# Matching ids by 32-row matmuls, late masks through other banks, and a tail by batch tiles in a recommendation tower

**Profile.** The page is one execution under the profiler, slowest core; times in us unless marked ns, Lnnn a source line. Parts: engine busy times, 40 slices in busy tenths (PEclk is TensorE's granted clock), DMA queues, the critical chain, the costliest instruction groups (busy, mean ns, idle before and its releaser), DMA issues.

```text
span 68.0 us, 941 instructions
## 1 busy us (share of the span) xinstructions
PE 58.0 (85%) x274; PEld 34.6 (51%) x277; DVE 46.1 (68%) x105; ACT 37.1 (55%) x95; POOL 38.1 (56%) x44
## 2 busy tenths in 40 slices
PE   3999587745596997589999999989999999999980
PEld 1334133112132323245758486858888878988810
DVE  4859998885999998899999964129363056228220
ACT  0669699991939899999729830240340322031210
POOL 1476877868868868778678688687687000000000
PEclk9999999999999999999999999999999999999999
DMA  0699999999999999999999511011111000000000
GB/s 0 155 348 249 336 388 358 386 372 385 391 380 386 389 363 373 390 388 372 358 376 357 174 40 33 19 35 23 19 36 31 19 0 0 0 0 0 1 0 1
DMA packets 6361, 13.49 MB, mean 198 GB/s; under 512 B 1731, under 2 KB 2372, under 8 KB 6357
## 3 DMA queue, kind: packets, MB, share of 16 engines
q1 hardware_dynamic: 4690, 11.92, 49.7%
q0 software_dynamic: 1280, 1.31, 7.0%
q10 hardware_dynamic: 386, 0.21, 1.1%
HBM read 13.43 MB, written 0.00 MB: 197 GB/s over the span
## 4 chain that ended last, share of the span: by engine, by line
PE 51%; DMA 22%; ACT 17%; DVE 3%; issue 3%; SPq 1%; DVEq 0%
PE h_ps L506 29%; DMA tables_sb<-tables 22%; ACT onehot L316 6%; PE look_ps L521 5%; ACT tables_sb L341 3%; PE pair_ps L482 3%; ACT mask L320 3%; PE pair_ps L521 3%; PE turn_ps L521 3%; ACT left L348 2%; PE h_ps L426 2%; PE look_ps L450 2%; DVE masked L633 2%; ACT sums_t L328 1%; PE h_ps L408 1%
## 5 line engine op out<-in xcount | busy, mean ns | idle before, releaser
L281 POOL DMA_INDIRECT gathered<-large,gid_sb x40 | 37.9, 948 | 14.2 <-issue 11.9
L506 PE MATMUL h_ps<-z,w_sb 128*128 128x256 f32 (+2 forms) x96 | 24.4, 385 | 0.7 <-DVE z L676 0.3
L615 DVE TENSOR_REDUCE row_sums<-tables_sb 128x16 f32<-128x1024 f32 (+3 forms) x16 | 18.8, 1188 | 1.8 <-DMA tables_sb<-tables 1.5
L506 PEld LDWEIGHTS h_ps<-z,w_sb 128*128 128x128 f32 (+2 forms) x96 | 17.1, 190 | 4.4 <-issue 1.6
L316 ACT ACTIVATE onehot<-h_ps,consts_sb 128x1024 bf16<-128x1024 f32 (+1 forms) x15 | 15.6, 1088 | 3.5 <-PE h_ps L426 1.9
L676 DVE TENSOR_TENSOR z<-pair_ps,left 128x256 f32<-128x256 f32 (+1 forms) x12 | 4.9, 423 | 8.5 <-ACT left L348 7.4
L408 PE MATMUL h_ps<-zeros 128*128 128x512 bf16 x17 | 6.6, 387 | 3.1 <-ACT onehot L316 2.1
L426 PE MATMUL h_ps<-slot_query,row_w 128*128 128x512 bf16 x28 | 8.2, 379 | 0.0
L328 ACT ACTIVATE sums_t<-turn_ps 128x256 bf16<-128x256 f32 x8 | 2.9, 384 | 9.4 <-PE turn_ps L471 5.3
L348 ACT ACTIVATE left<-pair_ps 128x256 f32<-128x256 f32 x12 | 4.4, 389 | 5.3 <-PE pair_ps L482 5.2
L408 PE MATMUL turn_ps<-zeros 128*128 128x512 bf16 x18 | 5.7, 486 | 1.2 <-DVE zeros L695 1.2
(11 more groups left out here) (64 smaller groups left out, 57.4 us busy)
## 6 DMA issues: line engine op xcount, KB each, us to landing
tables_sb<-tables SPq DMA_DIRECT2D x6, 640.0 KB, 9.7
tables_sb<-tables SPq DMA_DIRECT2D x7, 512.0 KB, 8.4
w_sb<-w SPq DMA_DIRECT2D x6, 256.0 KB, 7.8
gathered<-large,gid_sb POOLq DMA_INDIRECT x40, 5.5
tables_sb<-tables SPq DMA_DIRECT2D x2, 320.0 KB, 9.1
w_sb<-w SPq DMA_DIRECT2D x1, 512.0 KB, 7.3
sel_sb<-selectors SPq DMA_DIRECT2D x2, 192.0 KB, 7.3
rid_sb<-row_ids SPq DMA_DIRECT2D x1, 256.0 KB, 2.9
```

Source lines behind the costliest of these rows:

```text
L281: pool.indirect_dma_start(out=gathered[:, t, n, :], out_offset=None, in_=large[n], in_offset=bass.IndirectOffsetOnAxis(ap=gid_sb[:, k:k + ...
L506: last = nc.tensor.matmul(h1_ps[:, m, cols], w1_sb[0:rows, c, m * P:(m + 1) * P], z[0:rows, c, cols], start=(n == 0), stop=(c == CHUNKS - ...
L615: step(nc.vector.tensor_reduce(row_sums[:, f0:f1, 0:blocks], tables_sb[:, a:b, :].rearrange("p (f c) d -> p f c d", c=blocks), op=ALU.add, ...
```

**Timings so far.**

| What | Before |
| --- | --- |
| median of 3 runs | 69.07 us |
| profiled execution, its own time | 69.87 us |
| its span | 68.0 us |
| TensorE busy | 58.0 us (85%) |
| VectorE busy | 46.1 us (68%) |
| ScalarE busy | 37.1 us (55%) |
| GpSimd busy | 38.1 us (56%) |
| DMA | 13.49 MB, mean 198 GB/s |
| chain that ended last | PE 51%, DMA 22%, ACT 17%, DVE 3% |

**Computes.**

```python
# 512 rows of the batch, 39 fields; tables of 1000, 1250, 12500 or 125000 rows of 64 floats
e = jnp.stack([tbl_f[ids[:, f]] for f in range(39)], axis=1)     # (512, 39, 64), a loop for short
s = jnp.sum(e, axis=-1)                                           # (512, 39)
z = s[:, ROW] * s[:, COL]                                         # the 741 pairs i < j
h = jnp.concatenate([z, dense_ctx], axis=1)                       # (512, 757)
h = jnp.maximum(h @ W_top1 + b_top1, 0.0)                         # (512, 512)
h = jnp.maximum(h @ W_top2 + b_top2, 0.0)                         # (512, 256)
y = h @ W_top3                                                    # (512, 1)
```

**Change tried.** Block digits come from the row ids, so the loads of `block_ids` and `block_w` (128 KB each) and four `slot_query` products go. One-hot matmuls contract over 32 rows. Masks of groups 4 to 7 are matched one by one in the pairs' banks, after the units. Groups and splits are cut differently, and the last chunk, both later layers included, goes by tiles of 128 for the second half of the batch.

```diff
-GROUP_SIZE = [4, 4, 4, 3, 4, 4, 2, 4]
+GROUP_SIZE = [4, 4, 4, 3, 4, 3, 3, 4]
-SPLITS = [(0, 2), (2, 4), (4, 6), (6, 7), (7, 8)]
+SPLITS = [(0, 2), (2, 3), (3, 4), (4, 5), (5, 6), (6, 7), (7, 8)]
-LATE_FIELDS = [(0, 5), (5, 7)]
+LATE_FIELDS = [(0, 3), (3, 7)]
-CHUNK_PAIRS = [105, 128, 128, 126, 128, 126]
+CHUNK_PAIRS = [105, 126, 128, 128, 128, 126]
...
+FIELDS = [("fields", f) for f in range(0, NS, 2)]
+UNITS = FIELDS[:6] + [("blocks", 0)] + FIELDS[6:9] + [("blocks", 2)] + FIELDS[9:]
+LATE_BLOCKS = [(4, 0), (5, 1), (6, 0), (7, 0)]
...
-            load(block_w_sb[0:B_ROWS, :], block_w, block_w_loaded)
...
-            act.dma_start(bid_sb[:, :], block_ids).then_inc(bid_loaded, 16)
...
-            for g in range(GROUPS):
-                make_row_weights(g)
+            for g in range(3):
+                make_weights(g)
...
+            for u in range(5):
+                evict_unit(u)
+                make_weights(u + 3)
+            for u in range(5, 15):
                 evict_unit(u)
             copy_sums(0, 0)
             copy_sums(0, 1)
-            evict_unit(15)
             copy_left(0)
             copy_left(1)
-            for u in range(16, 19):
-                evict_unit(u)
-            sum_large(0, NL)
+            evict_unit(15)
+            evict_unit(16)
+            for k in range(len(LATE_BLOCKS)):
+                evict_late_blocks(k)
+            sum_large(0, 7)
...
-            def unit(u, fill=1):
+            def unit(u, fill=2):
...
-                        last = nc.tensor.matmul(h1_ps[:, bank + n, :], row_w[:, g, :], slot_query[:, j + n, :],
-                                                start=True, stop=True)
+                        last = nc.tensor.matmul(h1_ps[:, bank + n, :], match_w[rows, g, 0:P], row_query[rows, :], start=True,
+                                                stop=True)
...
+            def late_blocks(k):
+
+                g, bank = LATE_BLOCKS[k]
+                if k < 2:
+                    pe.wait_ge(z_ready, k + 1)
+                else:
+                    pe.wait_ge(blocks_evicted, 1 if k == 2 else k)
+                match_blocks((g,), pair_ps[:, bank:bank + 1, :]).then_inc(blocks_matched, 1)
...
-            layer1(1, lambda i: i == 0 and collect(5) or i == 2 and (select(2), lookups(6)) or i == 3 and select(3))
-            add_zeros(2)
-            layer1(2)
-            collect(6)
-            place(0)
-            layer1(3, lambda i: i == 0 and (select(4), select(5)))
-            layer1(4, lambda i: i == 1 and lookups(7))
+            select(2)
+            select(3)
+            layer1(2, lambda i: i == 3 and lookups(6))
+            layer1(3, lambda i: i == 0 and place(0) or i == 1 and collect(6))
+            select(4)
+            select(5)
+            layer1(4, lambda i: i == 2 and lookups(7))
...
-            layer1(10, lambda i: i == 0 and spread_last(1))
-            layer1(11)
-            layer2(1, 0)
-            layer2(1, 1)
-            layer3()
+            layer1(10)
+            layer1_tile(0)
+            spread_last(1)
+            layer2(0)
+            layer1_tile(1)
+            layer3(0)
+            layer2(1)
+            layer3(1)
...
             spread_sums(0)
+            multiply_last(0)
             spread_sums(1)
-            multiply_pairs(11)
-            relu1(1, 1)
-            relu1(1, 3)
-            top_of_half0()
...
+            multiply_last(1)
+            for t in range(2):
+                relu1_tile(t, 1)
+                relu1_tile(t, 3)
+                relu2(t, 1)
```

More of the change, by code:

```diff
@@ L84, with build @@
 COPIES = [(0, 0), (0, 1), (1, 0), (1, 1), (2, 0), (3, 0), (4, 1), (5, 1)]
[L87 to L98, removed]
+FIELDS = [("fields", f) for f in range(0, NS, 2)]
+UNITS = FIELDS[:6] + [("blocks", 0)] + FIELDS[6:9] + [("blocks", 2)] + FIELDS[9:]
+LATE_BLOCKS = [(4, 0), (5, 1), (6, 0), (7, 0)]
+SLOT_OF = [(g, j) for g in range(GROUPS) for j in range(GROUP_SIZE[g])]
+ONEHOTS_BY = [UNITS.index(("fields", (GROUP_FIRST[g + 1] - 1) // 2 * 2)) + 1 for g in range(GROUPS)]
+MASKS_BY = {g: UNITS.index(("blocks", g // 2 * 2)) + 1 for g in range(4)}
+F_ROW_BIAS, F_BLOCK_BIAS, F_STEP, F_DELTA, F_B2, F_W3, F_INT = 0, 1, 2, 3, 11, 13, 15
+F_ALL = F_INT + 2
 B_COLLECT, B_IDENT = 0, 244
 B_ALL = B_IDENT + P
-def build(nc, gather_ids, row_ids, block_ids, tables, large, consts, coef, block_w, bconsts, selectors, w1, w2, top, ident, dense_t,
-          out):
+def build(nc, gather_ids, row_ids, tables, large, consts, coef, bconsts, selectors, w1, w2, top, ident, dense_t, out):
     fp32, bf16, i32 = mybir.dt.float32, mybir.dt.bfloat16, mybir.dt.int32
@@ L204, in build @@
         z_ready = sem("z_ready")
-        layer1_done = [sem(f"layer1_done_{h}") for h in range(2)]
-        h1_ready = [[sem(f"h1_ready_{h}_{m}") for m in range(4)] for h in range(2)]
+        layer1_done = [sem(f"layer1_done_{k}") for k in range(3)]
+        h1_ready = [[sem(f"h1_ready_{k}_{m}") for m in range(4)] for k in range(3)]
         layer2_done = [sem(f"layer2_done_{h}") for h in range(2)]
-        h2_ready = [sem(f"h2_ready_{m}") for m in range(2)]
+        h2_ready = [[sem(f"h2_ready_{t}_{m}") for m in range(2)] for t in range(2)]
         layer3_done = sem("layer3_done")
@@ L250, in _ @@
             load_tables(1, 1)
+            load_tables(2, 0)
             load(bconsts_sb[:, :], bconsts, bconsts_loaded)
-            for g in (2, 3, 4):
-                load_tables(g, 0)
-                load_tables(g, 1)
+            load_tables(2, 1)
+            load_tables(3, 0)
+            load_tables(3, 1)
             load_selectors(0, 0, 1)
+            load_tables(4, 0)
+            load_tables(4, 1)
+            load_w1(0)
             load_tables(5, 0)
             load_tables(5, 1)
-            load_w1(0)
             load_tables(6, 0)
@@ L335, in sum_large, with sum_blocks @@
                 last.then_inc(scalar_sums, 1)
-            def sum_blocks(f):
-                act.wait_ge(tables_loaded[GROUPS - 1][0], 16)
-                for c in range(WIDE):
+            def sum_blocks(g, half, f, c0, c1):
+                act.wait_ge(tables_loaded[g][half], 16)
+                for c in range(c0, c1):
                     rows = tables_sb[:, FIRST_BLOCK[f] + c, :]
@@ L353, in relu1, with relu1_tile, relu2 @@
                 nc.scalar.activation(h1[:, m, cols], h1_ps[:, m, cols], ACT.Relu).then_inc(h1_ready[h][m], 1)
[L355 to L358, removed]
+            def relu1_tile(t, m):
+                cols = slice(HALF + t * P, HALF + (t + 1) * P)
+                act.wait_ge(layer1_done[1 + t], m + 1)
+                nc.scalar.activation(h1[:, m, cols], h1_ps[:, m, cols], ACT.Relu).then_inc(h1_ready[1 + t][m], 1)
+            def relu2(t, m):
+                act.wait_ge(layer2_done[1], 2 * t + m + 1)
+                nc.scalar.activation(h2[:, m, t * P:(t + 1) * P], h2_ps(1, m)[:, t * P:(t + 1) * P], ACT.Relu,
+                                     bias=consts_sb[:, F_B2 + m:F_B2 + m + 1]).then_inc(h2_ready[t][m], 1)
             def copy_y():
-                act.wait_ge(layer3_done, 1)
+                act.wait_ge(layer3_done, 2)
                 nc.scalar.activation(y[:, :], y_ps, ACT.Copy).then_inc(y_ready[1], 1)
-            for g in range(GROUPS):
-                make_row_weights(g)
[L366 to L369, removed]
+            for g in range(3):
+                make_weights(g)
+            for a, b in ((0, DENSE), (DENSE, DENSE + 1)):
+                act.dma_start(z[CHUNK_PAIRS[0] + a:CHUNK_PAIRS[0] + b, 0, :], dense_t[a:b, :]).then_inc(dense_loaded, 16)
+            for u in range(5):
+                evict_unit(u)
+                make_weights(u + 3)
+            for u in range(5, 15):
                 evict_unit(u)
@@ L382, in _ @@
             copy_left(3)
-            sum_blocks(NS - 4)
+            sum_large(7, NL)
+            sum_blocks(7, 0, GROUP_FIRST[7], 0, WIDE)
+            sum_blocks(7, 1, NS - 1, 0, 2)
             copy_sums(2, 0)
@@ L420, in unit @@
                     keep_warm(fill, h1_ps[:, bank, :])
[L421 to L425, removed]
-                        last = nc.tensor.matmul(h1_ps[:, bank + n, :], row_w[:, g, :], slot_query[:, j + n, :],
-                                                start=True, stop=True)
-                else:
-                    g = 2 * UNITS[u][1]
-                    if g == 0:
-                        pe.wait_ge(block_rows_cleared, 2)
+                kind, k = UNITS[u]
@@ new lines, in unit @@
+                if kind == "fields":
+                    pe.wait_ge(row_query_ready, 1)
+                    for n in range(min(2, NS - k)):
+                        g, j = SLOT_OF[k + n]
+                        rows = slice(SLOT * j, SLOT * (j + 1))
+                        pe.wait_ge(match_w_ready, g + 1)
+                        last = nc.tensor.matmul(h1_ps[:, bank + n, :], match_w[rows, g, 0:P], row_query[rows, :], start=True,
+                                                stop=True)
```

(143 more changed lines are left out.)

121 lines of the change are left out of this document (61 added, 60 removed).

**Estimate beforehand.** ScalarE was taken as full from 24.0 to 29.8 us, VectorE to 38.85, then TensorE to the end. 69.07 - 1.0 (earlier third-stage chunk) + 0.15 (tail) gave near 68.2, put at 68.1 us for VectorE slack, range 66.8 to 69.4.

**Effect.** The kernel now needs 8.7% more time.

The changed kernel takes 75.3 us (74.92 to 75.73) against 68.95 us before, a ratio of 1.087 with a 95% interval of 1.081 to 1.093: clearly slower, where 68.1 us had been forecast, and outside the forecast range. Ratios in this document are taken over executions within 1.5% of the fastest of the same kernel and are not quotients of the medians, so they differ a little from these (75.3 over 68.95 is 1.092).

A forecast was written before the change was run, and what follows sets the result against it.

The forecast's parts named there:

- the first layer would start earlier: Before layer 1: six and a half two-bank evictions ahead instead of nine, up to 2.5 us, of which 1.8 kept.
- two loads less: Two loads of 128 KB fall away, 0.7 us at 379 GB/s, so VectorE's full stretch starts 0.7 us earlier.
- the multiplies of the third stage: VectorE, with two more splits (1.6 us) and 0.2 us less to sum, reaches them at about 39.4 us, not 39.70.
- the full stretch behind: TensorE takes up the third-stage chunk at 39.8 us instead of 40.8; the saturated stretch after it keeps this 1.0 us.
- The tail by tiles: At the end: halved last steps against TensorE's wait for the second tile's multiply, 0.1 to 0.2 us lost.
- The halved last steps: In the tail: the last layer-3 step and the ReLU before it are halved, about 0.45 us together.
- The wait that was forecast: In the tail: TensorE waits some 0.6 us for the second tile's multiply, done before the first tile's ReLUs.
- The strongest way to the other side: Full VectorE gets two splits, the earlier start worth nothing; last small tables' lookups slip 1 us, tail 0.5 more: 70.2 us.

**Why the prediction was wrong.**

The main cause of the loss is the new order of the middle of the kernel, with the cut of the splits that belongs to it. With these put back, and the thin matmuls and the tail by tiles left in, the kernel took 70.94 us instead of 75.3; 4.4 of the 6.35 us were gone (as ratios to the kernel before, 1.024 instead of 1.087). The order costs in two ways.

First, it puts the lookups of group 5, the sixth group of small tables, after the second of the twelve layer-1 steps (a step is one chunk of pairs for one half of the batch), and behind them a chain over three engines (lookup, mask, collect, copy, select, copy, multiply) with no layer-1 work beside it: from 33.57 to 37.14 us TensorE had 1.0 us of work. Before, the same links were woven into the first two layer-1 steps. VectorE's new order has its part in this: it had the parts that these lookups read ready at 33.17 us instead of 30.48.

Second, the granted clock fell after that stretch to 0.50, the lower level of 1.2 GHz, and eight layer-1 records took 3.65 us instead of some 1.9. With matmuls on zeros put in those waits, and nothing else changed, the profiled clock stayed at 1.00 there, the time from the third to the seventh step shrank from 13.05 to 11.40 us, and the kernel took 74.37 us. This run and the one with the old order both had the clock's early fall (near 10 us) and not the later one; their profiled spans are 72.4 and 69.4 us, so order and splits cost 3.0 us of span without the clock.

The Trainium skill, page "TensorE: Matmul & The Clock Gate", section "What's actually happening", says that a gate passes a part of the clock pulses, set by how busy the array has lately been. The traces agree: from 38 to 40 us the granted clock was 1.00 before the change, 0.50 after the stall, and 1.00 again with the waits filled.

Point by point:

- That the first layer would start earlier because fewer evictions stand ahead of it was right, and the size was near: 1.23 us by the traces, with 1.8 expected.
- That two loads less would let VectorE's work start 0.7 us earlier was right in direction: the parts of the first groups were complete at 14.46 us instead of 15.89. But TensorE, at the low clock, came to their lookups only at 16.63 us, and VectorE stood still for 2.77 us. The first masks came at 17.23 us instead of 17.68, so most of the gain was gone there.
- That VectorE would reach the multiplies of the third stage, those for the fifth and sixth layer-1 steps, at 39.4 us, earlier than the 39.70 of before, was the step that failed. It added up VectorE's busy time, since VectorE had been full, and took the order for free. They started at 44.10 us, and from 29.80 to 38.85 us VectorE was busy for less time than before (7.71 us instead of 8.75): it waited for TensorE, which waited for it. The same holds for the claim that the full stretch behind would keep a gain of 1.0 us: it kept its own length (13.97 us instead of 14.02 from the seventh step to the end of the eleventh), and started 4.5 us late.
- The clock was not thought of at all. It had been full in the profile of before (one of five later executions of that kernel had a mean of 0.975, and took 71.09 us), and the change took away eight warm-up matmuls, put 0.4 us of weight making between the first evictions and made the one-hot matmuls thin. With 128 rows instead of 32 and all else the same, the clock stayed full from 8 to 17 us (0.62 in the changed kernel) and the third step came 0.84 us earlier; the time was 74.83 us instead of 75.3, within the spread. With the old order put back this early fall was still there and the first layer started no later for it (29.43 us; 29.66 with 128 rows and a full clock). Whether the warm-up matters was not settled: with 18 matmuls the mean clock of three executions was 0.932, 0.977 and 1.00.
- The tail by tiles was to lose 0.1 to 0.2 us and lost more: with the end of before put back alone the kernel took 74.57 us, 0.7 less, and from the end of the eleventh step to the last copy the changed kernel's trace has 7.85 us against 6.39 before. The halved last steps did bring something: from the last layer-2 matmul to the copy of y 0.84 us instead of 1.19, 0.35 of the 0.45 forecast. The wait that was forecast, since VectorE does the second tile's multiply ahead of the first tile's ReLUs, came too, 0.43 us instead of some 0.6. But the second spread matmul, one that adds the last pairs' sums (0.23 us), and a layer-3 step of the first tile (0.53 us) moved into the tail, and two layer-2 blocks of the second tile took 2.0 us where half of the old ones would be 1.74. This term was mis-sized, because one wait and the halved steps were counted and not what was moved in.
- The strongest way to the other side that was named, 70.2 us, had a VectorE overloaded by the two splits, the last small tables' lookups slipping by 1 us and the tail losing 0.5. Both losses happened, and larger: those lookups came at 46.07 us instead of 41.56, and the tail took 1.46 us more. But the cause given was not the one at work, since VectorE was less busy, not more.

With the order, the thin matmuls and the tail all undone, 1.3 us of loss remained (70.35 us against 69.09 on that chip). Two matmuls on zeros per unit instead of one, the shorter warm-up, the weights made between the first evictions, and the new cut of groups and chunks were left in; none was tried alone there, so this stays open.

**What to carry to other kernels.**

When engines run fixed programs in order, price a new order by walking the semaphores through all of them, not by adding the busy time of the fullest one. Look for a chain that crosses engines with none of the bottleneck's work placed beside it, and weave work in before moving anything else. And count what a stall does to TensorE's clock: here a stretch of 3.57 us with 1.0 us of work in it brought 1.65 us more at the low level. In a tail, list what moves in beside what gets shorter.

**What the runs showed of the hardware.**

- In this kernel, matmuls over 32 rows did not hold the clock as those over 128 rows did: with the same program, the granted clock from 8 to 17 us was 0.62 with 32 rows and 1.00 with 128. With the old order put back, two matmuls on zeros took 1.03 us near 10 us beside 32-row matmuls, and 0.60 beside 128-row ones.
- Two 32-row one-hot matmuls of 512 columns, on different row slots, took 0.32 us in the chain at the full clock, two over 128 rows 0.45 us. The Trainium skill, page "TensorE: Matmul & The Clock Gate", section "Packing small matmuls — row/col tiling", says that matmuls at different tile positions can run at once in one array; the 0.32 us agrees with a partial overlap.
- The clock's fall was repeatable in the changed kernel (0.930 to 0.931 in four executions) and changed from one execution to the next with a longer warm-up (0.932, 0.977 and 1.00, the last without a trace), so one profile doesn't tell whether a kernel is safe from it.
- A mean clock of 1.00 may be no measurement. The profile of the kernel with the old order has no record of the clock, and reads 1.00; yet two matmuls on zeros took 1.03 us there from 7.48 to about 13.9 us and 0.60 us later. The durations of one and the same matmul show the level where the record is missing.
